# Reciprocals of the attention denominators spread over partitions by DMA, and biased keys kept in PSUM

## The edit

The reciprocals of 8 blocks (then of 5) are stored to DRAM, and for each block four DMA transfers read them back, each row repeated for the 32 partitions of its head, into `zb` in SBUF. The selection matmuls, their matrices and the split of z are gone. VectorE multiplies q by `zb` in SBUF, right behind the low part of the first half's keys; in the last image GpSimd does this, ScalarE copies the product to PSUM, and VectorE takes the low part from there. The outputs of a block come three steps behind its place in the image instead of two. The keys of a half have a PSUM bank each (two in turn): bias and position are added there in place, the high and the low part are taken from there, and ScalarE writes the relu to `kt` for GpSimd's key sums afterwards. The addition of the key bias to the position rows, in the first image, moves from GpSimd to VectorE, and the first image is normalised from its first load in `q`.

```diff
-        q = sb("q", [P, NBLK - 1, CC, BLK])
-        q_tail = sb("q_tail", [P, CC, HALF])
+        q = sb("q", [P, QSLOTS, CC, BLK])
+        q_tail = sb("q_tail", [P, 2, CC, HALF])
...
-        psTK = ps("psTK", [P, 2, BLK])
-        psT, psK = psTK[:, 0], psTK[:, 1]
-        psX = ps("psX", [P, 4, BLK])
+        psT = ps("psT", [P, BLK])
+        psK = ps("psK", [P, 2, BLK])
+        psX = ps("psX", [P, 3, BLK])
+
+
+        zd = nc.dram_tensor("z_rows", (2, P, BLK), F32, kind="Internal").ap()
...
+            def store_z(n, g):
+
+                if n > 0:
+                    t = 7 if g == 0 else LAST
+                    sp.wait_ge(zb_landed[(NBLK * (n - 1) + t) % 2], zb_no(n - 1, t))
+                sp.wait_ge(rc_ready, 4 * n + 2 * g + 2)
+                sp.dma_start(zd[g], zt[:, g, :]).then_inc(z_stored[g], 16)
+
+            def load_zb(n, t):
+
+                wait(sp, u_ready, blk_no(n, t) - 2)
+                sp.wait_ge(z_stored[t // 8], 16 * (n + 1))
+                k = size(t)
+                r = 32 * (t % 4) + 8 * (t % 8 // 4)
+                rows = zd[t // 8, r:r + 8, 0:k].rearrange("(c h) n -> h c n", c=CC)
+                for h in range(HPC):
+                    sp.dma_start(zb_of(n, t)[32 * h:32 * h + 32], rows[h].partition_broadcast(HD)).then_inc(
+                        zb_landed[(NBLK * n + t) % 2], 16)
...
+                if t == 1 and not first(n):
+                    store_z(n - 1, 0)
+                    load_zb(n - 1, 0)
+                if t == 5 and not first(n):
+                    store_z(n - 1, 1)
...
-                wait(pe, kt_ready, half_no(n, h) - 1)
+                wait(pe, kr_ready, half_no(n, h) - 2)
...
-            def spread_z(n, t, banks):
-                k = size(t)
-                if t in (0, 8):
-                    pe.wait_ge(zm_ready, 2 * n + t // 8 + 1)
-                for c in range(CC):
-                    last = mm(banks[:, c, 0:k], esel[:, t % 8 // 4, t % 4, c, :], zmix[:, t // 8, 0:k],
-                              start=True, stop=True)
-                last.then_inc(zb_done, 1)
...
-                if has_z(n, t - 1) if t else has_z(n - 1, LAST):
-                    zn, zt_ = z_of(n, t - 1) if t else z_of(n - 1, LAST)
-                    wait(pe, u_ready, blk_no(zn, zt_))
-                else:
-                    wait(pe, q_saved, two_no(qn, qt, 0) - CC)
-                query(qn, qt, 0, 3)
+                wait(pe, q_saved, two_no(qn, qt, 0) - CC)
+                if n > 0 and n < B and t in (1, 3):
+                    pe.wait_ge(zt_ready, 2 * (n - 1) + (1 if t == 1 else 2))
+                query(qn, qt, 0, 2)
...
-                if t != 1 and has_z(n, t):
-                    z_step(n, t)
-                if t == 1 and not first(n):
-                    m_product(n - 1, psX[:, 1])
...
             def key_add(n, h):
-                s = pos_slot(h)
+                s = pos_slot(n, h)
                 dve.wait_ge(pos_landed[s], pos_no(n, h))
                 if first(n):
+                    both = posb[:, s, :].rearrange("p (i n) -> p i n", i=TILES)
+                    v.tensor_tensor(both, both, bk_b[:], ALU.add).then_inc(pos_added, 1)
                     dve.wait_ge(pos_added, h + 1)
-
-                wait(dve, ks_done, half_no(n, h) - (1 if h == 0 else 2))
-                wait(dve, kh_ready, half_no(n, h) - (1 if h == 0 else 2))
                 dve.wait_ge(k_done, half_no(n, h))
-                v.tensor_tensor(kt[:, h % 2, :], psK[:], posb[:, s, :], ALU.add).then_inc(kt_ready, 1)
+                v.tensor_tensor(psK[:, par(n, h), :], psK[:, par(n, h), :], posb[:, s, :], ALU.add).then_inc(kt_ready, 1)
 
             def key_low(n, h):
-                hp = h % 2
+                hp = par(n, h)
                 dve.wait_ge(kh_ready, half_no(n, h))
-                v.tensor_tensor(kk[:, hp, :, 1, :], kt[:, hp, :].rearrange("p (i n) -> p i n", i=TILES), kk[:, hp, :, 0, :],
-                                ALU.subtract).then_inc(kl_ready, 1)
+                v.scalar_tensor_tensor(out=kk[:, hp, :, 1, :], in0=psK[:, hp, :].rearrange("p (i n) -> p i n", i=TILES),
+                                       scalar=0.0, in1=kk[:, hp, :, 0, :].bitcast(F32),
+                                       op0=ALU.max, op1=ALU.subtract).then_inc(kl_ready, 1)
+
+            def scale(n, t):
+                dve.wait_ge(zb_landed[(NBLK * n + t) % 2], zb_no(n, t))
+                v.tensor_tensor(q_of(n, t), q_of(n, t), zb_of(n, t), ALU.mult).then_inc(u_ready, 1)
...
-            def scale_q(n, t, banks):
-                dve.wait_ge(zb_done, blk_no(n, t))
-                v.tensor_tensor(q_of(t), q_of(t), banks[:, :, 0:size(t)], ALU.mult).then_inc(u_ready, 1)
...
                 key_low(n, 2 * t)
-                if t == 0 and not first(n):
+                if has_u(n, t):
+                    scale(*u_of(n, t))
+                if t == 0 and junction:
                     g_total(n - 1)
                 if has_out(n, t):
                     on, ot = out_of(n, t)
                     residual(on, ot, psX[:, 0:2])
-                if t == 1 and not first(n):
-                    z_mixed(n - 1, 0)
-                elif has_z(n, t):
-                    scale_q(*z_of(n, t), psX[:, 2:4])
-                if t in (3, 4) and not first(n):
+                if t in (3, 4) and junction:
                     invert(n - 1, 1, (t - 3,))
                 if t < LAST:
                     x_low_t(n, 2 * t + 1)
                     key_add(n, 2 * t + 1)
-                    if t == 1 and not first(n):
-                        scale_q(n - 1, 0, psX[:, 2:4])
...
+            def u_low(n, t, u):
+                dve.wait_ge(uh_ready, blk_no(n, t))
+                v.tensor_tensor(u[:, 1, :, 0:size(t)], psK[:, :, 0:size(t)], u[:, 0, :, 0:size(t)],
+                                ALU.subtract).then_inc(ul_ready, 1)
...
             def key_high(n, h):
-                hp = h % 2
+                wait(act, g_done, half_no(n, h) - 2)
                 act.wait_ge(kt_ready, half_no(n, h))
-                a(kt[:, hp, :], kt[:, hp, :], ACT.Relu).then_inc(kr_ready, 1)
-                wait(act, g_done, half_no(n, h) - (1 if h == 0 else 2))
-                act.wait_ge(kr_ready, half_no(n, h))
-                a(kk[:, hp, :, 0, :], kt[:, hp, :].rearrange("p (i n) -> p i n", i=TILES), ACT.Copy).then_inc(kh_ready, 1)
+                a(kk[:, par(n, h), :, 0, :], psK[:, par(n, h), :].rearrange("p (i n) -> p i n", i=TILES),
+                  ACT.Relu).then_inc(kh_ready, 1)
+
+            def key_keep(n, h):
+
+                wait(act, ks_done, half_no(n, h) - 2)
+                act.wait_ge(kl_ready, half_no(n, h))
+                a(kt[:, par(n, h), :], psK[:, par(n, h), :], ACT.Relu).then_inc(kr_ready, 1)
...
+                    act.wait_ge(u_ready, blk_no(n - 1, t))
+                    if t > 0:
+                        act.wait_ge(ul_ready, blk_no(n - 1, t - 1))
+                    else:
+
+                        act.wait_ge(zt_ready, 2 * n)
+                    a(psK[:, :, 0:size(t)], q_of(n - 1, t), ACT.Copy)
+                    u_high(n - 1, t, u[t % 3], two_no(n - 1, t - 3, 1) if t >= 2 else 0)
...
-            def pos_add(h):
-                s = pos_slot(h)
-                pool.wait_ge(pos_landed[s], pos_no(0, h))
-                both = posb[:, s, :].rearrange("p (i n) -> p i n", i=TILES)
-                g.tensor_tensor(both, both, bk_b[:], ALU.add).then_inc(pos_added, 1)
...
+            def scale(n, t):
+                pool.wait_ge(zb_landed[(NBLK * n + t) % 2], zb_no(n, t))
+                pool.wait_ge(u_ready, blk_no(n, t) - 1)
+                g.tensor_tensor(q_of(n, t), q_of(n, t), zb_of(n, t), ALU.mult).then_inc(u_ready, 1)
...
+            for t in (LAST - 1, LAST):
+                scale(B - 2, t)
+                u_low(B - 2, t, uhl)
             for t in range(NBLK):
-                u_low(B - 1, t, u[t % 3])
-
+                scale(B - 1, t)
```

More of the change, by code:

```diff
@@ L22 @@
 GRP1 = 16
-SLOTS8 = 8
+QSLOTS = 13
 WIN = 12
@@ L153, in build @@
         zt_ready = sem("zt_ready")
+        z_stored = [sem(f"z_stored{i}") for i in range(2)]
+        zb_landed = [sem(f"zb_landed{i}") for i in range(2)]
         rc_ready = sem("rc_ready")
-        zh_ready = sem("zh_ready")
-        zm_ready = sem("zm_ready")
-        zb_done = sem("zb_done")
         u_ready = sem("u_ready")
@@ L211, in hl_of, with q_of, q_gone, xn_of @@
             return tail_or(hl_tail[:], hl, t, 4)
[L213 to L217, removed]
+        def q_of(n, t):
+            return q_tail[:, n % 2] if t == LAST else q[:, ((NBLK - 1) * n + t) % QSLOTS]
+        def q_gone(n, t):
+            return (n - 2, LAST) if t == LAST else divmod((NBLK - 1) * n + t - QSLOTS, NBLK - 1)
+        def xn_of(n, t):
+            return xn[:, (NBLK * n + t) % 2, :, 0:size(t)]
+        def par(n, h):
+            return (NHB * n + h) % 2
+        def zb_of(n, t):
+            return zb[:, (NBLK * n + t) % 2, :, 0:size(t)]
```

(135 more changed lines are left out.)

244 lines of the change are left out of this document (95 added, 149 removed).

## The program it belongs to

```python
xt = group_norm(x).reshape(B, C, N).transpose(0, 2, 1)
q, k, v = split(xt @ qkv_w.T + qkv_b)
q = relu(q)
k = relu(k + pos_enc)
# per head:
z = 1.0 / (einsum('bic,bc->bi', q, k.sum(axis=1)) + 1e-06)
kv = einsum('bjc,bjd->bcd', k, v)
out = einsum('bic,bcd,bi->bid', q, kv, z)
y = x + out @ proj_w.T + proj_b
```

## Where the time went without the edit

| what | value |
|---|---|
| median of 3 runs | 2817.7 us (2816.16 to 2819.84) |
| the profiled execution's own time | 2818.06 us |
| its span in the trace | 2816.3 us |
| TensorE busy (matmul) | 2708.0 us, 96% |
| VectorE busy | 2023.7 us, 72% |
| ScalarE busy | 1756.4 us, 62% |
| GpSimd busy | 1583.0 us, 56% |
| DMA queue q1, share of 16 engines | 59.2% |
| granted TensorE clock, mean | 0.996 |

### Its profile

The page is one execution under the profiler, slowest core; times in us unless marked ns, Lnnn a source line. Parts: engine busy times, 40 slices in busy tenths (PEclk is TensorE's granted clock), DMA queues, the critical chain, the costliest instruction groups (busy, mean ns, idle before and its releaser), DMA issues.

```text
span 2816.3 us, 45056 instructions
## 1 busy us (share of the span) xinstructions
PE 2708.0 (96%) x16228; PEld 2296.0 (82%) x16228; DVE 2023.7 (72%) x2734; ACT 1756.4 (62%) x2563; POOL 1583.0 (56%) x1022
## 2 busy tenths in 40 slices
PE   4889999999999999999999999999999999999998
PEld 3777878888788887888888788887888888888886
DVE  6657767777777776767777677777767777676666
ACT  3556666666666666666666666666656666666662
POOL 3745656556555555656556465555655556555554
PEclk9999999999999999999999999999999999999999
DMA  8555657556565665646556565665756656564445
GB/s 267 192 166 176 220 162 221 179 190 213 167 219 177 203 203 171 221 158 217 182 188 207 172 218 175 203 201 169 229 168 203 201 173 221 158 198 162 156 133 182
DMA packets 291899, 536.37 MB, mean 190 GB/s; under 512 B 20832, under 2 KB 40416, under 8 KB 291680
## 3 DMA queue, kind: packets, MB, share of 16 engines
q1 hardware_dynamic: 291680, 533.48, 59.2%
HBM read 421.99 MB, written 111.41 MB: 189 GB/s over the span
## 4 chain that ended last, share of the span: by engine, by line
PE 70%; DVE 11%; ACT 7%; issue 6%; POOL 4%; DMA 1%; ACTq 0%; SPq 0%; DVEq 0%; POOLq 0%
PE psX L520 17%; PE psX L480 14%; PE psTK L458 13%; PE psG L470 10%; PE psG L472 5%; PE psTK L449 4%; PE psX L497 3%; DVE kk L774 3%; DVE kt L769 2%; ACT kt L999 2%; PE psX L506 2%; ACT kk L1002 2%; ACT xn L976 2%; POOL hl L1122 2%; DVE q L792 1%
## 5 line engine op out<-in xcount | busy, mean ns | idle before, releaser
L1122 POOL TENSOR_TENSOR hl<-xn,hl 128x512 fp32r<-128x512 f32 x384 | 498.4, 1320 | 597.4 <-ACT hl L988 597.3
L1142 POOL TENSOR_TENSOR kacc<-kacc,kt 128x512 f32<-128x512 f32 x368 | 534.3, 1452 | 460.0 <-ACT kt L999 460.0
L774 DVE TENSOR_TENSOR kk<-kt,kk 128x512 fp32r<-128x512 f32 x400 | 490.2, 1225 | 331.3 <-ACT kk L1002 331.3
L458 PE MATMUL psTK<-wqk,hl 128*128 128x256 f32 x4608 | 647.0, 290 | 11.7 <-POOL hl L1122 10.8
L470 PE MATMUL psG<-kk,xt 128*128 128x512 f32 x1600 | 590.2, 403 | 35.5 <-DVE kk L774 35.3
L480 PE MATMUL psX<-hl,wqk 128*128 128x512 f32 x2304 | 599.5, 395 | 0.2 <-DVE q L792 0.2
L458 PEld LDWEIGHTS psTK<-wqk,hl 128*128 128x128 f32 x4608 | 576.8, 191 | 18.6 <-POOL hl L1122 16.0
L999 ACT ACTIVATE kt<-kt 128x512 f32<-128x512 f32 x400 | 252.9, 632 | 514.5 <-DVE kt L769 514.5
L520 PE MATMUL psX<-uhl,mhl 128*128 128x512 f32 (+1 forms) x2376 | 556.5, 383 | 14.6 <-issue 11.8
L520 PEld LDWEIGHTS psX<-uhl,mhl 128*128 128x128 f32 x2376 | 434.1, 188 | 109.1 <-issue 17.8
L480 PEld LDWEIGHTS psX<-hl,wqk 128*128 128x128 f32 x2304 | 407.4, 188 | 91.4 <-issue 0.8
(11 more groups left out here) (120 smaller groups left out, 2527.2 us busy)
## 6 DMA issues: line engine op xcount, KB each, us to landing
xa<-in_x SPq DMA_DIRECT2D x196, 512.0 KB, 4.8
posb<-pos_plus_bk SPq DMA_DIRECT2D x375, 256.0 KB, 2.7
xs<-in_x SPq DMA_DIRECT2D x184, 512.0 KB, 4.0
xr<-in_x SPq DMA_DIRECT2D x184, 512.0 KB, 3.7
y<-xr SPq DMA_DIRECT2D x184, 512.0 KB, 4.8
posb<-in_pos SPq DMA_DIRECT2D x25, 256.0 KB, 2.7
pos_plus_bk<-posb SPq DMA_DIRECT2D x25, 256.0 KB, 3.1
q<-in_x SPq DMA_DIRECT2D x12, 512.0 KB, 5.5
```

Source lines behind the costliest of these rows:

```text
L458: last = mm(psK[:, i * C:(i + 1) * C], hl_of(t)[:, a, c, s:s + P], wqk[:, w, c, C:2 * C], start=(j == 0), stop=(j == len(terms) - 1))
L774: v.tensor_tensor(kk[:, hp, :, 1, :], kt[:, hp, :].rearrange("p (i n) -> p i n", i=TILES), kk[:, hp, :, 0, :], ALU.subtract).then_inc(kl_r ...
L1122: g.tensor_tensor(hl_of(t)[:, 1, :, s], xn[:, t % 2, :, s], hl_of(t)[:, 0, :, s], ALU.subtract).then_inc(xl_ready, 1)
L1142: g.tensor_tensor(both, both, kt[:, h % 2, :], ALU.add).then_inc(ks_done, 1)
```

## Expected

The prediction took TensorE to bound the kernel where the change acts, busy 173.45 of 176.00 us in a stretch of one image. Its sum was 2817.7 - 92 - 15 + 12 = 2723 us, within 2695 to 2778.

## Measured

Faster: a run takes 1.6% less time than it did.

| | before | after |
|---|---|---|
| median | 2817.47 us (4 runs, 2816.16 to 2819.84) | 2771.57 us (4 runs, 2769.52 to 2775.77) |
| span of the profiled execution | 2816.3 us | 2771.7 us |
| TensorE busy | 2708.0 us | 2621.0 us |
| VectorE busy | 2023.7 us | 1795.8 us |
| DMA queue q1, share of 16 engines | 59.2% | 74.4% |

The ratio is 0.9838, with a 95% interval of 0.9821 to 0.9855: 46 us faster, where 95 were forecast.

The account below looks back on a forecast made before the run.

Parts of the forecast that it names:

- the removed matmuls give 92 us: In full steps, spreading matmuls leave TensorE's queue: 0.46 us a step, about 5.75 an image, 92 us less over 16 images.
- The shorter key chain saves 15 us of waits: Gram matmuls waited about 23 us over 16 images for low parts of keys; the shorter chain removes 15.
- The last image costs 12 us: In the last image, store, load, product, copy and low part follow each other with little TensorE work: 12 us added.
- The product takes 2.4 us on VectorE: Product from two SBUF operands, block of 1024: estimated 2.4 us, from 1237 ns for 512 columns; with PSUM 1210 ns.
- VectorE's load in an image's stretch: In a stretch of one image, VectorE's busy time stays near its 129 us.
- The DMA share there: Extra reads for the spread, 512 KB a block, lift the DMA share from 0.62 to an estimated 0.74.
- The named risk: Product waits for DMA in VectorE's queue, delaying the residual: 0.6 us over 200 steps, 120 us, time 2843; slower: 0.07.

## Afterwards

### Why the prediction had the direction right and the size wrong

The forecast was 2723 us, and the time is 2771.6. Three stretches are told apart here: the first image, up to the eight matmuls that sum its keys; the middle, from there to the same matmuls of the last image; and the last stage, from there to the end. The main cause of the shortfall is the last stage. There the rows of reciprocals come by DMA too late for GpSimd's products, and with little other work left for TensorE it grew from 68.3 to 113.4 us. With the last image's store and loads of rows left out, the kernel took 2736.8 us, 34.8 less.

- **TensorE bounds the middle, and the removed matmuls give 92 us.** The mechanism was right, the size too large. In a step their place took 0.46 us, and the transposes now follow the output at once. With two matmuls of the same size put back into 180 steps, 83 us at that price, the kernel took 2837.8 us in its one run, 66.2 more, and the middle took 63.0 more. So this term was worth some 63 us in the middle, where 86 were forecast for its 15 images: with the matmuls gone TensorE waits 21.5 us, with them back 8.5, for the residual of an image's short last block. Some 7 us of the difference stay open.
- **The shorter key chain saves 15 us of waits.** Too small for the middle, too large for the whole. In the middle TensorE's waits for the keys' low part fell from 21.9 to 1.3 us, but in the first image they rose from 13.4 to 23.5, so over the whole kernel they fell by 10.5. With the matmuls put back the middle was still 38.6 us shorter than before the change. Besides those waits, 2.75 us of this is an output block that only moved to the end, and an 11.8 us wait ahead of the output is gone, by what no run shows; the rest is not split. The middle was forecast at 101 us less (86 and 15) and measured 101.6 less: two errors cancel, which is luck.
- **The last image costs 12 us.** This is the step that failed most: the last stage grew by 45.1 us. The forecast named the chain of store, load, product, copy and low part, but 12 us is the size of one pass through it (from a request at 2712.20 us to the end of the low part at 2724.30). It is paid again every two blocks, 14.5 us where TensorE needs 5.5: two buffers let the rows of a block be requested only after the product two blocks earlier, in SyncE's in-order queue the request stands behind a store that waits for an output, and in VectorE's the residual that makes this output stands behind the low part of the next block. With the requests ahead of the stores the kernel took 2757.7 us, 13.9 less; with four buffers as well, 2747.4 us, 24.2 less. The pace of this loop was not worked out in the forecast. The 10.6 us between four buffers and no rows are not split further: what is left there are four issues of some 0.43 us for each block, their landings, and the store of the last five blocks' reciprocals, 7.47 us in that kernel's chain of waits and 4.98 in the chain of the kernel after, which goes out long after these reciprocals are ready.
- **The first image was given no term.** It lost 11.9 us. ScalarE now writes the kept keys after VectorE's low part, which in this image stands behind 2.46 us of statistics, and the next block's normalisation comes behind that in ScalarE's queue. With the normalisation put ahead, in the first image alone, the kernel took 2758.6 us, 12.9 less. The addition of the key bias on VectorE, which looked like the culprit, is at most a small part of it: put back on GpSimd it gave 3.0 us, no more than the runs scatter.
- **The product takes 2.4 us on VectorE.** Wrong by a factor of two, without effect on the sum, since VectorE had slack: it took 1.25 us. The price came from a row of the same operand kind, 1237 ns for 512 columns, whose time held a wait for GpSimd (below). VectorE's load in an image's stretch fell from 129.0 to 122.7 us, where no change was forecast. The DMA share there was estimated at 0.74 and came out at 0.79.
- **The named risk, a product that waits for its rows and makes the residual behind it late.** It happens, but once an image and not in each step: at an image's first block, whose rows are requested only when the store of the reciprocals to DRAM has landed (store issued at 882.91 us, request at 888.36). VectorE's timeline after, and TensorE's query behind it:

```profile
892.60 1.79 DVE L795 TENSOR_TENSOR q<-q,zb 128x1024 f32<-128x1024 f32 x1 [1.36 <-DMA zb<-z_rows]
...
894.31 0.86 DVE L807 SCALAR_TENSOR_TENSOR xr_tail<-psX,biases,xr_tail 128x256 f32<-128x256 f32 x2
...
895.23 1.64 PE L536 MATMUL psX<-hl,wqk 128*128 128x512 f32 x6 [1.37 <-DVE xr_tail L807]
```

  That is the wait of 21.5 us in 14 images, 1.5 us each, where the risk was priced at 0.6 us in each of 200 steps, a price that the forecast does not work out.

The terms by place: the middle came out 0.3 us better than forecast, the first image 11.9 worse, and the end 38.9 worse (45.1 against 12 less the last image's 5.8 of matmuls). Together they are the 50 us between the forecast of -95 us and the -44.6 us between the two profiled spans. What the remedies for the first image and for the end give together was not run.

### What to carry to other kernels

A change that takes work off the bounding engine is priced in the steady stretch by that engine's timeline, but the first and the last pass over the data need sums of their own: there little work is left to hide a new transfer, and its cost can be the pace of the whole loop (request, landing, use, buffer free), not one latency. Where an in-order queue both stores results and requests inputs, look for a store that waits for a result ahead of a request that some later result needs; moved ahead here, the requests were worth 13.9 us. When an operation is made to wait for another engine, ask what stands behind it in its own queue.

### What the runs showed of the hardware that was not expected

In these traces VectorE's operations with two SBUF operands are slow only beside GpSimd. The low part of the keys of the kernel before, beside GpSimd's key sum:

```profile
1099.93 1.30 POOL L1142 TENSOR_TENSOR kacc<-kacc,kt 128x512 f32<-128x512 f32 x1
1100.52 1.25 DVE L774 TENSOR_TENSOR kk<-kt,kk 128x512 fp32r<-128x512 f32 x1 [1.43 <-ACT kk L1002]
...
1103.72 1.30 POOL L1142 TENSOR_TENSOR kacc<-kacc,kt 128x512 f32<-128x512 f32 x1 [2.49 <-ACT kt L999]
1104.39 1.17 DVE L774 TENSOR_TENSOR kk<-kt,kk 128x512 fp32r<-128x512 f32 x1 [0.23 <-ACT kk L1002]
```

Both end 0.54 us after GpSimd's operation does (1101.77 against 1101.23, 1105.56 against 1105.02), whenever they began. Early in the first image, with GpSimd idle, the same operation took 0.67 us. Of its 400 in this trace, 64 met no GpSimd operation and took 0.63 to 0.69 us; the other 336 ended 0.54 to 0.59 us after one did. The low part of the output's matrix, also from two SBUF operands of 512 columns, took 679 to 685 ns in all 16 images. By the Trainium skill, "SBUF — State Buffer", section "SBUF: two separate sides", such an operation and one of GpSimd that reads SBUF take a shared pair of ports as an exclusive lock, and the later one blocks until the first is done; the trace agrees: the operation ends these 0.54 us behind GpSimd's, 0.13 less than it takes alone. So 1237 ns was the price of a meeting, and doubling it for 1024 columns was wrong: the product, in a step at 1103.98 us with GpSimd idle from 1102.21 to 1105.60, took 1.22 us.

The granted clock of TensorE fell at the end of the last image. Two blocks of twelve matmuls of the kernel after (window, its length, PE busy, granted clock, DMA share, GB/s):

```profile
2709.90:2714.90 5.00, 5.00 (x12) 0.56 0.59 172
2716.60:2719.60 3.00, 2.96 (x12) 1.00 0.52 156
```

The first block came after 4.44 us without a matmul and ran mostly at the lower level (1.2 GHz is 0.50), in 5.0 us; the second came after 1.71 us and ran at 2.4 GHz, in 3.0 us. By the Trainium skill, "TensorE: Matmul & The Clock Gate", section "What's actually happening", the clock's lower level is that of an idle engine; the trace agrees in that, with 0.56 behind the long wait and 1.00 behind the short one. So a late row cost TensorE up to 2 us more in the block behind it. How much that makes of the 45.1 us by which the last stage grew was not measured by itself. In the last stage TensorE was busy for 70.7 us at a mean clock of 0.82, and for 58.2 us at 0.92 with the rows left out, for the same 284 matmuls; but in the chain of waits from 2705 to 2735 us TensorE does not appear, so in that stretch its slower matmuls did not set the pace.
